# A wait at every fourth token tile in GpSimd's row of scatters

**Profile.** How to read it: one execution, slowest core, us unless ns; L and a number is a source line. 1 busy time by engine, 2 the same in 40 slices (tenths; PEclk the granted TensorE clock), 3 DMA queues, 4 the chain that set the end, 5 groups by cost and what they waited for, 6 DMA issues and landing times.

```text
span 1311.2 us, 21015 instructions
## 1 busy us (share of the span) xinstructions
PE 1015.6 (77%) x6294; PEld 766.2 (58%) x6294; DVE 823.4 (63%) x2010; ACT 603.9 (46%) x1263; POOL 349.4 (27%) x412
## 2 busy tenths in 40 slices
PE   3749189954999776778469999779999999986376
PEld 2437179953777543444335656457888888873254
DVE  7846046865666586778656566557455455476985
ACT  3454027743443375778336566533333333232474
POOL 3086604444000104665331222021111100115300
PEclk9969589985999896899679999979999999996599
DMA  6943506755200021221500000000000002100001
GB/s 203 175 131 111 184 25 208 232 177 185 68 18 6 1 74 29 65 63 53 165 9 14 13 8 1 25 24 25 25 24 24 16 8 96 64 3 15 0 17 48
DMA packets 81986, 86.33 MB, mean 66 GB/s; under 512 B 12076, under 2 KB 75327, under 8 KB 81903
## 3 DMA queue, kind: packets, MB, share of 16 engines
q1 hardware_dynamic: 75374, 68.23, 18.2%
q0 software_dynamic: 6528, 17.04, 4.0%
HBM read 60.39 MB, written 24.85 MB: 65 GB/s over the span
## 4 chain that ended last, share of the span: by engine, by line
PE 56%; DVE 14%; ACT 10%; issue 9%; POOL 4%; DMA 3%; another core or an unknown queue 2%; DVEq 1%; SPq 0%; ACTq 0%; POOLq 0%
PE bank L935 13%; PE bank L956 6%; PE bank L2925 3%; PE bank L1882 2%; PE bank L2963 2%; PE bank L2569 2%; DVE ln_stat L216 2%; PE bank L1908 2%; PE bank L2956 2%; ACT tern L2376 1%; POOL ln_rstd L242 1%; PE bank L1810 1%; DMA f_back<-f_outputs 1%; PE bank L2163 1%
## 5 line engine op out<-in xcount | busy, mean ns | idle before, releaser
L935 PE MATMUL bank<-xhi,whi 128*128 128x512 f32 x256 | 102.1, 399 | 6.0 <-PE bank L956 3.4
L935 PE MATMUL bank<-xlo,whi 128*128 128x512 f32 x256 | 101.0, 395 | 0.0
L935 PE MATMUL bank<-xhi,wlo 128*128 128x512 f32 x256 | 100.9, 394 | 0.0
L876 DVE TENSOR_TENSOR work<-work,bank 128x512 f32<-128x512 f32 x64 | 43.9, 687 | 78.6 <-PE bank L935 77.6
L854 ACT ACTIVATE ahi<-work 128x512 fp32r<-128x512 f32 x64 | 40.5, 632 | 110.3 <-DVE work L876 110.3
L822 POOL TENSOR_TENSOR wlo<-raw,whi 128x1536 fp32r<-128x1536 f32 x8 | 28.1, 3509 | 226.7 <-ACT whi L836 226.7
L956 PE MATMUL bank<-whi,ahi 128*128 128x256 f32 x256 | 73.4, 287 | 10.9 <-DVE alo L878 10.9
L851 ACT ACTIVATE work<-bank 128x512 f32<-128x512 f32 x64 | 38.2, 598 | 88.1 <-PE bank L935 87.9
L878 DVE TENSOR_TENSOR alo<-work,ahi 128x512 fp32r<-128x512 f32 x64 | 48.2, 754 | 44.7 <-ACT ahi L854 44.7
L956 PE MATMUL bank<-wlo,ahi 128*128 128x256 f32 x256 | 72.8, 285 | 0.0
L956 PE MATMUL bank<-whi,alo 128*128 128x256 f32 x256 | 72.8, 285 | 0.0
(11 more groups left out here) (513 smaller groups left out, 2997.8 us busy)
## 6 DMA issues: line engine op xcount, KB each, us to landing
f_got<-f_sorted SPq DMA_DIRECT2D x39, 129.0 KB
f_sorted<-clear_row SPq DMA_DIRECT2D x1, 4992.0 KB, 24.0
f_back<-f_outputs SPq DMA_DIRECT2D x18, 256.0 KB, 2.8
raw<-in_L_ffn_w SPq DMA_DIRECT2D x24, 176.0 KB
tern_raw<-in_L_ffn_gate_w SPq DMA_DIRECT2D x8, 512.0 KB
tern_raw<-in_L_ffn_up_w SPq DMA_DIRECT2D x8, 512.0 KB
tern_raw<-in_L_ffn_down_w SPq DMA_DIRECT2D x8, 512.0 KB
ctx_in<-in_ctx SPq DMA_DIRECT2D x32, 128.0 KB, 2.7
```

What stands on the lines that cost most here:

```text
L876: dve.tensor_tensor(act32[0:m, u % 2, :], silu[0:m, u % 2, :], bank[2 + u % 2][0:m, :], ALU.mult).then_inc(s.hid, 1)
L935: mm = pe.matmul(bank[2 * mat + u % 2][0:m, :], up_w(w, slot, mat, c, q), x[:, c, cols], start=j == 0, stop=j == 3 * DC - 1)
```

**Old kernel.**

| | us |
|---|---|
| median of 3 runs (lowest to highest) | 1312.31 (1310.51 to 1314.02) |
| the profiled execution, its own time | 1313.03 |
| its span | 1311.2 |
| PE busy | 1015.6 (77%) |
| DVE busy | 823.4 (63%) |
| ACT busy | 603.9 (46%) |
| POOL busy | 349.4 (27%) |
| mean granted clock of TensorE | 0.897 of full speed |

**Computes.**

```python
logits = x @ gate_w.T
scores = jax.nn.softmax(logits, axis=-1)
topk_w, topk_idx = jax.lax.top_k(scores, K)                # E, I, K = 8, 176, 2
topk_w = topk_w / jnp.sum(topk_w, axis=-1, keepdims=True)
h = jnp.einsum('th,ehi->eti', x, w1)
g = jnp.einsum('th,ehi->eti', x, w3)
y_all = jnp.einsum('eti,eih->eth', jax.nn.silu(h) * g, w2)
y_sel = y_all[topk_idx, tok]
y = jnp.sum(y_sel * topk_w[..., None], axis=1)
shared = jax.nn.silu(x @ sw1) * (x @ sw3) @ sw2
return (y + shared).reshape(hidden_states.shape)
```

**Modification.** GpSimd waits ahead of the scatters of tiles 4, 8 and 12 until the scatters of tiles 3, 7 and 11 have landed. All else stays, the scatters' order too.

```diff
-            LOW_PARTS = 4
+            LOW_PARTS, SCATTERED = 4, 4
...
                 for t in range(TILES):
                     if t + 1 < TILES:
                         payload(t + 1)
+                    if t and t % SCATTERED == 0:
+                        pool.wait_ge(sent[(t - 1) % LINES], sent_up_to(t - 1))
                     pool.wait_ge(p.lined, t + 1)
                     pool.wait_ge(p.rows[t % LINES], 16 * (t // LINES + 1))
                     for k in range(K):
```

**After the run.** New time over old: 0.9844, so faster.

The changed kernel takes 1294.11 us (median of 4 runs, 1291.66 to 1295.21) against 1312.68 us for the kernel before beside it: a ratio of 0.9844 (95% interval 0.9826 to 0.9863), 18.6 us less. The profiled execution took 1295.21 us, its span is 1293.3 us, and the mean granted clock of TensorE is 0.911 of full speed (0.897 before). The lines of the change sit two lower than before: the scatters are at L1585, the transposes of the routed tiles at L1843.

The account below looks back on a forecast made before the run. The prediction took a stall of the shared expert during GpSimd's scatters as the bound, with the drains' 7 us off the path. Half of a ceiling of some 18 us gave 1312 - 9 = 1303 us, range 1289 to 1320.

Parts of the forecast that it names:

- What bounds the stretch: Shared expert during GpSimd's 32 scatters: a stall, not arithmetic; waits of 18.56 and 11.21 us, 29.8 us together.
- What is late: In the two long waits: code or another hidden request is served late while scatters are outstanding.
- The cost of the waits: GpSimd's row: three drains cost about 3 x 2.3 = 7 us; sorted rows read from about 167 instead of 160 us.
- 22 us of slack: Between the first read of sorted rows, about 167 us, and TensorE's first use at 189.14; keeps the cost off the path.
- The ceiling: If both stalls vanished, routed tiles would start at 167 plus about 4 us, 171 instead of 189: some 18 us gained.
- I take half: Gain taken as half the ceiling of some 18 us: 1312 - 9 = 1303 us.
- each drain serves one request: Hidden requests get through at each drain: first stall ends near 142 instead of 149 us, second near 155 instead of 162.
- The strongest way to the other side: Requests still take 11 to 12 us; the row, 7 us longer, catches one more: about 1323 us; chance of slower 0.18.

**Why the prediction was wrong.**

The kernel got 18.6 us faster (ratio 0.9844, 0.9826 to 0.9863); 1303 us was forecast, a gain of 9 us, with a range of 1289 to 1320 us. The direction was right and 1294.11 us lies in the range, but the gain is twice the one forecast.

The main cause of the measured time: in the kernel before, TensorE's completion signals reached VectorE and ScalarE up to 30.5 us late while GpSimd issued two scatters every 2.61 us, and the shared expert stood still, with 29.8 us of long waits in the chain. The three waits thin the row out, the recorded delays shrink to 3.8 us at most, and the routed tiles start at 170.87 instead of 189.14 us. Slowing GpSimd by a small operation ahead of each tile, with no wait for any landing added, takes the delays away as well (1296.65 us at 3.23 us a tile, 1298.61 us at 3.40 us a tile).

- **What bounds the stretch** was read rightly: two waits of 18.56 and 11.21 us that no arithmetic explains, inside the row of scatters. That they hang on the row is shown: put off by about 9 us with its spacing kept, the row took such waits with it (1307.49 us).
- **What is late** was read only in part. The prediction took it for code or another hidden request that is served late while scatters are outstanding. It is the signal of a third engine: TensorE's updates were recorded at 139.65 and 162.28 us, and ScalarE, which waited for them, went on at 139.67 and 162.30 us. The end of the 18.56 us itself has no record in the kernel before; with scatters of 8 bytes a row the same wait ended with TensorE's update, 20.4 us late. Code it was not: no packet of the instruction queues was read inside either wait. One of 16,384 bytes was read at 126.7 us in 0.99 us, in the midst of the scatters. The Trainium skill ("Runtime: NRT & Kernel Launch", Instruction fetch mechanics) says that code comes in blocks of 16 KiB, fetched ahead of need, at a cost that is mostly hidden; the trace agrees on the size for this queue, and neither of the two waits was a fetch.
- **The cost of the waits** was put at 3 x 2.3 = 7 us for GpSimd; they held it for 7.6 us, and its last scatter came 8.5 us later. That this cost is off the path, with 22 us of slack, holds only as long as the stalls stay. With them gone the routed tiles wait for the end of the row, and its delay is in the time.
- **The ceiling**, routed tiles at 171 us and some 18 us gained, was met within 0.2 us (170.87), but by luck in its terms: the first read of sorted rows was put at 167 and came at 168.71 us, and the load was put at about 4 us and took 2.2 us to the first routed tile.
- **The step that failed** is "I take half": 9 us of gain, put halfway without a reason of its own, beside a picture in which each drain serves one request and each stall ends 7 us earlier and stays. The first long wait did end as pictured, at 141.15 us (142 forecast), but VectorE had been idle only since 137.18 and not since 130.27 us, and the second did not come. The delay is a lag that grows while scatters are issued without relief. Cut off after four tiles it never gets long: of waits that no instruction's end explains ScalarE keeps 4.7 of 23.9 us and VectorE 4.0 us where it had 18.6 and 11.2, and behind them the end of the row decides. So the term of half the ceiling, 9 us, measured 18.6 us, all of the ceiling. With one wait only, ahead of tile 8, about half of the gain is left (1303.20 us against 1314.17), as the lag comes back behind it.
- **The strongest way to the other side**, a longer row that catches one more stall (1323 us), did not occur.

Of the 18.3 us by which the routed tiles start earlier, 2.3 us are clock: behind the long standstill TensorE's granted clock was 0.50, and 24 matmuls took 6.5 us where they took 4.2 us at full clock. The prediction had no such term.

Two other causes were tried and are out. Without SyncE's refills of the line buffers (no bytes of theirs from 120 to 160 us) the waits were 12.22 and 16.72 us and the routed tiles started at 189.32 us. With scatters of 8 bytes a row instead of 1032 the waits were 18.01 and 8.38 us and the tiles started at 188.92 us. These two ran once each; their verdict rests on the waits, not on their times.

Open stays what in a scatter delays the signals: its 128 rows, its 16 landing signals, or GpSimd's own work for it. None of the runs takes one of these alone. The two rows of even pace keep all three and only spread them. Open too is whether the recording of the trace has a part in it, as the trace loses records in the same stretch.

**What to carry to other kernels.**

When engines wait and the profile names no instruction that ended it ("remote" or "issue") while GpSimd issues a dense row of indirect DMAs, compare the recorded semaphore updates with the instructions that send them before blaming code or bandwidth: a late signal leaves no mark on the busy rows. A row that isn't on the critical path is worth slowing down, in small and even steps, until its own end becomes the bound; here 0.6 to 0.8 us more for each tile of 2.61 us was paid from slack. Once the row's end bounds, each further microsecond of slowing costs about one: the three waits issue the last scatter at 166.09 us, the even paces at 167.91 and 169.85 us, and the routed tiles start at 170.87, 172.44 and 174.48 us.

**What the runs showed of the hardware.**

- TensorE's completion signals can lag by 30.5 us behind its matmuls while two indirect DMAs of 128 rows are issued every 2.61 us. The lag was first seen some 11 us into the row (6.6 us, on the down product of 127.45). At 3.23 us for each pair no wait was over 2.2 us. Recorded signals from ScalarE to VectorE and back came within 0.01 us of their instruction's end in the same stretch.
- Far behind on signals, TensorE itself slows down: from 133.6 us on its last matmuls before the standstill come with gaps of up to 1.0 us that nothing in the profile explains, about 6 us after the lag began.
- The load on the DMA engines has no say in it: the longest delay was 30.5 us at 178 GB/s (before), 29.7 us at 103 GB/s (no refills) and 28.8 us at 80 GB/s (8-byte rows), rates of 120 to 160 us.
- In the same rows the trace holds few of the scatters' own landing signals: 73 of 512 in the kernel before, 221 in the changed one, 367 at 3.40 us a tile. Where a signal is missing from the trace, "issue" can stand for a wait that did have a releaser; the 18.56 us were such a wait, by its two waited-for signals, neither of which was recorded. Whether the recording has a part in the lag was not tried.
- TensorE's granted clock was 1.00 in 120 to 130 us and 0.50 in 140 to 160 us, in which it ran no matmul; the same 12 matmuls of the down product took 2.90 us right behind that and 1.43 us at full clock.
